# VectorE's extra work between two attention heads moves behind three maxima of the next head

### What is the reference?

```python
h = _layernorm(x, axis=-1) * (1 + ca) + sa
x = x + ga * _L0_attn_ref(h, ...)       # rope, causal softmax, 16 heads, output projection
h = _layernorm(x, axis=-1) * (1 + cb) + sb
x = x + gb * _L0_ffn_ref(h, ...)        # softmax over 15 gates, top 2, swiglu experts, shared expert
```

### What does the change do?

The extra work of head h, except the statistics of head 0, moves into a function that is called in the next iteration, behind the first three maxima. The statistics move within iteration 0, from its end to the place behind its first three maxima.

```diff
             def attention(b):
 
                 before, after = b > 0, b + 1 < B
-                for h in range(NH):
-                    if h + AHEAD < NH:
-                        maxima(b, h + AHEAD, STRIPS[:3])
-                    if h + 1 < NH:
-                        transposed_p(b, h + 1, (0, 1))
...
-                    if h + AHEAD < NH:
-                        maxima(b, h + AHEAD, STRIPS[3:])
-                    if h + 1 < NH:
-                        transposed_p(b, h + 1, (2,))
-                    head_lo(b, h)
-                    if h + AHEAD < NH:
-                        inverse(b, h + AHEAD)
+                def between_heads(h):
+
                     if before:
-                        if h == 0:
-                            dve.wait_ge(x_updated, 2 * b)
-                            statistics(ln2_s(b - 1), (b - 1) * TT)
                         if h == LN2_AT + 2:
                             router_logits(b - 1)
...
                     if after:
                         if h > NH - NKV:
                             rot_products(b + 1, h - (NH - NKV + 1))
+
+                for h in range(NH):
+                    if h + AHEAD < NH:
+                        maxima(b, h + AHEAD, STRIPS[:3])
+                    if h > 0:
+                        between_heads(h - 1)
+                    elif before:
+                        dve.wait_ge(x_updated, 2 * b)
+                        statistics(ln2_s(b - 1), (b - 1) * TT)
+                    if h + 1 < NH:
+                        transposed_p(b, h + 1, (0, 1))
...
+                    if h + AHEAD < NH:
+                        maxima(b, h + AHEAD, STRIPS[3:])
+                    if h + 1 < NH:
+                        transposed_p(b, h + 1, (2,))
+                    head_lo(b, h)
+                    if h + AHEAD < NH:
+                        inverse(b, h + AHEAD)
+                between_heads(NH - 1)
```

More of the change, by code:

```diff
@@ L1038, in attention @@
                             rot_products(b + 1, h - (NH - NKV + 1))
+                for h in range(NH):
[8 more added lines that the diff above has]
+                        transposed_p(b, h + 1, (0, 1))
+                    if before and h in (LN2_AT, LN2_AT + 1):
+                        rows_lo(ln2_n(b - 1), h - LN2_AT)
+                    if after and h in (LN1_AT, LN1_AT + 1):
+                        rows_lo(ln1_n(b + 1), h - LN1_AT)
+                    if h + AHEAD < NH:
[6 more added lines that the diff above has]
+                between_heads(NH - 1)
             def router_logits(b):
```

### What did one profiled run look like?

How to read it: one execution, slowest core, us unless ns; L and a number is a source line. 1 busy time by engine, 2 the same in 40 slices (tenths; PEclk the granted TensorE clock), 3 DMA queues, 4 the chain that set the end, 5 groups by cost and what they waited for, 6 DMA issues and landing times. The chain is left out here.

```text
span 1465.2 us, 29472 instructions
## 1 busy us (share of the span) xinstructions
PE 1310.2 (89%) x9791; PEld 901.2 (62%) x9791; DVE 1275.3 (87%) x2908; ACT 791.3 (54%) x2207; POOL 865.4 (59%) x1072
## 2 busy tenths in 40 slices
PE   2779999999999999999999999999999159999960
PEld 0346666666666666666666666666667148888840
DVE  5888789899989989998999899898884868999968
ACT  3258637843872586378438825863786234444420
POOL 0465458657856774786578567747864140356555
PEclk7899999999999999999999999999999579999985
DMA  6450131123104210411241043004131452344437
GB/s 241 103 156 1 30 80 37 34 70 93 46 1 105 69 34 19 112 44 34 57 103 48 2 101 73 26 16 117 44 145 69 102 173 66 100 128 129 125 114 264
DMA packets 78655, 121.31 MB, mean 83 GB/s; under 512 B 11711, under 2 KB 49730, under 8 KB 77388
## 3 DMA queue, kind: packets, MB, share of 16 engines
q1 hardware_dynamic: 66604, 96.18, 24.2%
q0 software_dynamic: 7680, 19.06, 3.8%
q10 hardware_dynamic: 4224, 4.19, 0.8%
HBM read 49.96 MB, written 29.57 MB: 54 GB/s over the span
## 5 line engine op out<-in xcount | busy, mean ns | idle before, releaser
L562 POOL TENSOR_TENSOR pr<-pr,rinv 128x512 f32<-128x512 f32 (+3 forms) x512 | 368.2, 749 | 177.9 <-DVE rinv L942 177.9
L552 POOL TENSOR_TENSOR rot<-rot,rt 128x512 f32<-128x512 f32 x160 | 209.3, 1313 | 190.0 <-DMA rt<-rot 189.1
L701 ACT ACTIVATE pr<-ps,negm 128x512 f32<-128x512 f32 (+3 forms) x512 | 270.1, 546 | 49.3 <-DVE negm L937 49.1
L708 ACT ACTIVATE pt_hi<-ps 128x512 f16<-128x512 f32 (+1 forms) x384 | 174.8, 528 | 102.7 <-PE ps L1377 101.6
L687 ACT CAST qk_hi<-rot 128x512 f16<-128x512 f32 x160 | 99.2, 620 | 235.7 <-POOL rot L552 235.7
L937 DVE TENSOR_REDUCE negm<-ps 128x1 f32<-128x512 f32 (+3 forms) x512 | 222.1, 478 | 0.0
L948 DVE SCALAR_TENSOR_TENSOR pt_lo<-ps,pt_hi 128x512 f16<-128x512 f32 (+1 forms) x384 | 214.7, 591 | 5.7 <-ACT pt_hi L708 2.9
L919 DVE TENSOR_TENSOR rot<-ps,ropes 128x1024 f32<-128x1024 f32 x160 | 194.5, 1221 | 26.1 <-PE ps L1275 19.4
L1377 PE MATMUL ps<-ident,pr 128*128 128x128 f32 x1280 | 163.4, 275 | 7.0 <-DVE pt_lo L948 6.4
L1273 PE MATMUL ps<-qk_hi 128*128 128x512 f16 (+3 forms) x512 | 154.9, 303 | 10.9 <-ACT pr L701 9.0
L1273 PE MATMUL ps<-pt_hi,v_hi 128*128 128x512 f16 (+3 forms) x512 | 153.7, 300 | 0.1
(11 more groups left out here) (197 smaller groups left out, 3056.2 us busy)
## 6 DMA issues: line engine op xcount, KB each, us to landing
rt<-rot SPq DMA_DIRECT2D x320, 128.0 KB, 2.3
xt<-expert_in SPq DMA_DIRECT2D x80, 130.0 KB, 2.1
yk<-results SPq DMA_DIRECT2D x16, 512.0 KB, 6.8
stage<-w_t SPq DMA_DIRECT2D x4, 1408.0 KB
expert_in<-hm_b SPq DMA_DIRECT2D x8, 512.0 KB, 5.3
xt<-expert_in SPq DMA_DIRECT2D x32, 128.0 KB, 2.1
out<-yo ACTq DMA_DIRECT2D x8, 512.0 KB, 5.3
rows_b<-mod_rows SPq DMA_DIRECT2D x8, 384.0 KB, 3.9
```

The source lines that it names most:

```text
L552: nc.gpsimd.tensor_tensor(rt1[:, r, :], rt1[:, r, :], rt2[:, r, :], ALU.subtract).then_inc(qk_rotated, 1)
L562: last = nc.gpsimd.tensor_tensor(p, p, rinv[:, slot, i:i + 1].to_broadcast([128, w]), ALU.mult)
L701: nc.scalar.activation(pr[:, slot, P_AT[i]:P_AT[i] + w], ps[:, bank, col:col + w], ACT.Exp, bias=negm[:, slot, i:i + 1], accum_out=rsum[:, ...
L708: nc.scalar.activation(pt_hi[:, h % 2, at:at + w], ps[:, bank, 0:w], ACT.Copy, scale=PSCALE).then_inc(probs_t_hi, 1)
```

### How fast was the old version?

| what | value |
|---|---|
| median of 3 runs | 1469.62 us |
| profiled execution, its span | 1466.87 us, 1465.2 us |
| TensorE busy, whole span | 1310.2 us (89%) |
| VectorE busy, whole span | 1275.3 us (87%) |
| ScalarE busy, whole span | 791.3 us (54%) |
| TensorE busy from 500 to 577 us (one attention phase), granted clock | 75.29 us, 1.00 |
| VectorE busy from 500 to 577 us | 69.27 us |
| waits of TensorE for exponentials before scores, whole span | 9.0 us in 29 waits |

### Did it help?

The kernel needs nearly the same time, 0.33% more.

The changed kernel takes 1473.62 us (median; 1471.42 to 1475.44), the kernel before, timed beside it, 1468.88 us. The ratio is 1.0033, 95% interval 1.0026 to 1.0040: 4.7 us slower.

A forecast was written before the change was run, and what follows sets the result against it. TensorE was taken as the limit in attention (busy 75.29 of 77 us). Head 0's loss, 7 x 1.0 = 7 us, less up to 2 us of gains elsewhere, gave about 5.5 us slower: 1475.0 us, range 1469.5 to 1480.0.

The forecast's parts named there:

- The delay of 1.4 us at head 0: Head 0's last strip of scores: statistics (1.82 us) before the fourth maximum make TensorE start it 1.4 us late.
- 1.0 us per sequence left after the next head's wait of 0.37 us is absorbed: TensorE one head later: 0.37 us of waiting absorbs part of head 0's delay, leaving about 1.0 us per sequence.
- Seven sequences add up, and nothing makes them good: Seven of eight sequences have the statistics: 7 x 1.0 = 7 us, which saturated TensorE does not make good.
- The sum, 7 x 1.0 less up to 2 us: Whole kernel: 7 us lost at head 0, less up to 2 us of gains elsewhere, about 5.5 us slower.
- 0 to 0.3 us per sequence of gain from the other pieces: From the second head on: first three exponentials may start sooner, the fourth does not; gain 0 to 0.3 us per sequence.
- The strongest way to the other side: Head 0's delay hides in VectorE idle time before its low half; about 1466 us; chance of over 0.2% faster 0.10.
- waits for late maxima vanish for good: Part of the argument for about 1466 us: TensorE's waits for late maxima, up to 0.6 us per sequence, disappear.

### Why the kernel became slower, and where the prediction held

**The main cause.** VectorE takes the maximum of each of a head's four strips of scores, ScalarE then the exponential, and TensorE's next strip of scores reuses the bank. The layer-norm statistics of the sequence before, 1.85 us of VectorE, moved inside iteration 0 to a place in front of the fourth maximum of head 3. ScalarE's fourth exponential waits 1.29 us for that maximum, and TensorE's last strip of scores 1.40 us for the exponential, once in each of seven sequences. With these statistics moved alone the kernel took 1475.73 us (ratio 1.0054 to the kernel before); with them put back and all the rest of the change left in it took 1465.83 us (0.9981).

**The delay of 1.4 us at head 0: right.** It was read off the old trace by shifting one maximum by the length of the statistics and following it through one exponential to one strip. It measured 1.40 us.

**1.0 us per sequence left after the next head's wait of 0.37 us is absorbed: right in kind, somewhat small.** That wait is gone, as forecast, and 0.56 us are made good there; but at the next head a wait grows from 0.21 to 0.45 us. So about 1.1 us are left at head 3 and 1.1 to 1.2 us at head 9. With the statistics moved alone about 1.1 us per sequence remain.

**Seven sequences add up, and nothing makes them good: right.** TensorE's lag grew to 5.45 us by the last attention phase. The sum, 7 x 1.0 less up to 2 us, gave 5.5 us; the ratio times 1468.88 us gives 4.8 us (3.8 to 5.9). That the sum came so near is in part luck. Both of its terms were too small: TensorE lost 8.3 us up to head 9 of the seven sequences, not 7, and got 3.1 us back behind it, not the 1.5 us that the sum took off; the two errors nearly cancel.

**0 to 0.3 us per sequence of gain from the other pieces: too small, and one step of it failed.** The argument was that the fourth maximum starts when it did, since only the order of the same work in front of it changes, so that TensorE waits out at the last strip what it gains at the first. But the work did not keep its length. The multiply of the routing choice had started 0.02 us after a GpSimd division of 1.04 us and taken 1.10 us, ending 0.08 us after it; behind the three maxima it takes 0.22 us, in all seven sequences. So the fourth maximum too comes 0.87 us sooner after the reciprocal that lets GpSimd divide, and TensorE keeps what it gains there, 0.32 us at the first strip and 0.12 us at the last, 3.1 us in seven sequences. Other moved pieces became longer: the four rotary pieces of the sequence that was read took 0.66 to 0.76 us before and 0.87 to 1.30 us after. With the statistics put back alone, TensorE's gain over a whole sequence is about 0.4 us. Put back in front of the maxima, beside the statistics put back, the multiply took 1.10 us again and the kernel 1469.58 us (1.0008): the gain was gone. That shows the choice as the source; that the multiply's length lets the gain stand is argued from the traces.

The Trainium skill, page "SBUF — State Buffer", section "Who interferes with whom", says that a VectorE instruction with two SBUF inputs contends with a GpSimd instruction that reads SBUF, and that the shared port is an exclusive lock, where the order of issue decides which of the two is blocked. The 1.10 us before, which end 0.08 us after the division, agree. So do the 0.22 us after: GpSimd is dividing there too, but the division that is running when the multiply begins ends 0.12 us later.

**The strongest way to the other side, that the delay hides in VectorE's idle time: did not happen.** That idle time lies behind the fourth maximum, in front of the head's low half; it takes up lateness of the low half and cannot help a maximum ahead of it. The other half of that argument, that waits for late maxima vanish for good, came true in part: the wait of 0.37 us at head 1 went under in the larger loss, the one at the routing choice (0.25 us) is gone.

**What was not foreseen: a second wait of the same size behind the first.** With the fourth maximum put in front of the statistics as well, the wait of 1.40 us vanished and the kernel took 1475.11 us (1.0046) all the same. The statistics also delay the reciprocal of head 3; GpSimd's division waits for it, the layer-norm shift stands behind the division in GpSimd's queue, and ScalarE waited 1.31 us for the shift, TensorE 1.6 us behind that. With the shift's chain put in front of the division too, this wait was gone and the kernel took 1464.09 us (0.9957); there the wait of 0.37 us at head 1 is gone for good as well. With that order of GpSimd's work alone, on the kernel before, it took 1474.99 us (1.0041), so the order is no gain of its own. So the wait for the fourth maximum is the one that bound in the changed kernel, but mending it alone mends nothing: the second way from the statistics to TensorE has to be free too. What freeing the second way alone would bring was not run.

### What carries over to other kernels?

Look at every consumer behind the new place of a moved piece, in each iteration where it runs: a move that is a plain swap in fifteen iterations was a move across a needed result in one, and that one set the outcome. When an engine's work is pushed back, follow each of its results to the engine that is the limit; the wait that shows can hide a second one as long, and taking the first away alone may then bring nothing. And the length of an instruction belongs to its place: see what the neighbour engine starts in the same moment before taking its duration along.

### What did the runs show of the hardware?

A VectorE multiply of 128 x 60 elements with both inputs in SBUF took 0.22 us with no GpSimd instruction beside it (the choice of the last sequence, at 1161.28 us in the kernel before), and 1.10 us when it began 0.02 us after a GpSimd division of 1.04 us. Small copies met something like it: the copy of the chosen weights, 128 x 8 elements, took 0.16 us in the kernel before and, behind the maxima, 0.80 us in the median (GpSimd dividing at that time), while a copy of the same size right ahead of it stayed at 0.16 us. The longer copy cost nothing that could be measured: with the statistics put back, TensorE kept the 0.44 us that it had gained just before.
